# A dynamic convolution with the mixed kernels held still and the pixels streamed, its images pipelined, and the next norm taken into it

## The chip, the cores and the metric

The kernel runs on one core of a Trainium2 chip. The time is the device time of one execution in microseconds (us). The core has a matrix engine (TensorE, PE in the profile; its weight loads are PEld), a vector engine (DVE), a scalar engine (ACT), GpSimd (POOL) and a queue that issues transfers (SP). Each engine runs its own instructions in order; they wait for each other by semaphores.

## The reference, cut to what matters

The network has four layers on 16 images of 64 channels and 32 x 32 pixels. Each layer normalises over the channels, adds a mixer's output to the state, normalises over the channels again and adds a mixture of experts. The change touches the mixer of the last layer, a convolution whose 3 x 3 kernel is mixed anew for each image, and the norm behind it:

```
pooled = x.mean(axis=(2, 3))
att    = sigmoid(pooled @ att_w.T)                    # 16 images x 4 kernels
agg_w  = einsum('bk,koipq->boipq', att, weight)       # a 64 x 64 x 3 x 3 kernel for each image
agg_b  = att @ bias
out    = conv3x3(x, agg_w, pad 1) + agg_b
inv    = gamma / sqrt(run_var + 1e-5)
out    = relu((out - run_mean) * inv + beta)
```

`x` is the normed state, and `out` is added to the state. Then `(t - mean) / sqrt(var + 1e-5)` over the 64 channels of each pixel gives the input of the experts.

## The kernel before, in words

`state` and `normed` lie in SBUF with 128 pixels on the partitions, 8 tiles of 128 pixels to an image and 64 channels to a tile. The program is a row of stages one behind the other; between two of them all engines meet. The last five are the experts of layer 2 of 4 (`image_experts`), a linear attention, the experts of layer 3, `dynamic_conv` (L1884) and the experts of layer 4. The stages of layers 1 and 2 ahead of them take most of the time and are not touched.

`dynamic_conv` first loads its weights (one block on SP), sets the padded image to zero and computes the batch norm's factors (L1931 to L1937). Then a hardware loop over the 16 images runs on each engine. For one image, POOL copies its 8 tiles twice side by side into `stage` (L1954). PE sums the pixels with a column of ones (L1965, 16 records) and transposes the tiles to channels on partitions (L1971). ACT copies the transposed image three times into the padded `image`, once for each horizontal shift (L2003): the shifts 0 and 1 on the two halves of the partitions, so that one product over 128 rows does two taps, shift 2 by itself with 64 rows. PE multiplies the pooled sum with the attention weights (L1976), ACT takes the sigmoid (L2008). DVE mixes four kernels of 6 x 64 columns into `mix_w` (L2025, L2027) and the biases into `shift`. PE then convolves (L1985): for each of 8 tiles 6 products, the 128 pixels of the image as the stationary operand and the 64 output channels of `mix_w` as the moving one; an f32 product is two records in the profile, so that is 96 records for an image. DVE scales the result (L2041), adds the shift (L2044) and adds the rectified sum to `state` (L2045). All tiles exist once, so an image's convolution waits for its own weights, and the next image's pooling and mixing wait for this image's end.

Behind the loop `image_experts` calls `layer_norm` (L151) for the whole state in four chunks: mean (L196), centring (L201), squares on ACT (L222), variance (L205), root, reciprocal, and scaling shared by DVE and POOL (L175). Then it loads the router's weights, routes all images (from L373) and mixes the experts in `mix_for_images`, whose loop is written out image by image and already carries a norm inside it (L606 to L634).

The two lines that set the order around the change are these, on DVE and on PE:

```
dve.wait_ge(*conv_done.now(b))         # before L2041: the image's whole convolution
pe.wait_ge(*weights_ready.now(b))      # before L1985: the kernels mixed for this image
```

Of the kernel before, what the change touches and what calls it, by code (L numbers as in the profile page):

```python
# [15 lines left out]
ALU = mybir.AluOpType  # L16
# [4 lines left out]
N = H * W  # L21
P = 128
# [1860 lines left out]

def dynamic_conv(k, c, w):  # L1884

    nc = k.nc
    name, kernels, side = "dyn", 4, 3
    pairs = 2 * side
    padded = H + side - 1
    staged = k.counter("image_staged")  # L1890
    pooled = k.counter(f"{name}_pooled")
    pool_copied = k.counter(f"{name}_pool_copied")
    gate_ready = k.counter(f"{name}_gate_ready")
    gate_done = k.counter(f"{name}_gate_done")
    transposed = k.counter("image_transposed")
    image_ready = k.counter(f"{name}_image_ready", side)
    weights_ready = k.counter(f"{name}_weights_ready")
    conv_done = k.counter(f"{name}_conv_done")
    conv_taken = k.counter(f"{name}_conv_taken")
    shift_ready = k.counter(f"{name}_shift_ready")  # L1900
    steps = k.counter(f"{name}_steps", 2 * kernels + 2)
    prepared = k.counter(f"{name}_prepared", 0)
    deviation = k.counter(f"{name}_deviation")
    with ExitStack() as ctx:
        kernel_w = k.sbuf(ctx, f"{name}_kernel_w", [P, kernels, pairs, C])
        att_w = k.sbuf(ctx, f"{name}_att_w", [C, kernels])
        biases = k.sbuf(ctx, f"{name}_biases", [P, kernels, C])
        gamma, beta, run_mean, run_var, inv, offset, shift = (
            k.sbuf(ctx, f"{name}_{n}", [P, 1, C])
            for n in ("gamma", "beta", "run_mean", "run_var", "inv", "offset", "shift"))  # L1910
        stage = k.sbuf(ctx, f"{name}_stage", [P, TILES, 2, C])
        image = k.sbuf(ctx, f"{name}_image", [P, 2, padded, W])
        pool = k.sbuf(ctx, f"{name}_pool", [C, P])
        gate = k.sbuf(ctx, f"{name}_gate", [P, kernels])
        mix_w = k.sbuf(ctx, f"{name}_mix_w", [P, pairs, C])
        scaled = k.sbuf(ctx, f"{name}_scaled", [P, TILES, C])
        pool_ps = k.psum(ctx, f"{name}_pool_ps", [C, HALF])
        gate_ps = k.psum(ctx, f"{name}_gate_ps", [P, HALF])
        image_ps = k.psum(ctx, f"{name}_image_ps", [P, N])
        conv_ps = k.psum(ctx, f"{name}_conv_ps", [P, TILES, C])  # L1920
        load_constants(k, [
            (kernel_w[:], w["L3_conv_weight"]), (att_w[:], w["L3_conv_att_w"]),
            (biases[:].rearrange("p k c -> p (k c)"), w["L3_conv_bias"].partition_broadcast(P)),
            *((to[:, 0, :], w[f"L3_conv_{n}"].partition_broadcast(P)) for to, n in (
                (gamma, "gamma"), (beta, "beta"), (run_mean, "run_mean"), (run_var, "run_var")))])
        with nc.Block() as block:
            @block.vector
            def _(dve):
                step = Chain(prepared, dve)
# [3 lines left out]
                dve.wait_ge(deviation.sem, 1)  # L1933
# [3 lines left out]
                step.then(v.tensor_tensor(offset[:], beta[:], offset[:], ALU.subtract))  # L1937

            @block.scalar
            def _(act):  # L1940
                act.wait_ge(prepared.sem, 1)
                nc.scalar.activation(run_var[:], run_var[:], ACT.Sqrt).then_inc(deviation.sem, 1)
                act.wait_ge(deviation.sem, 1)
# [3 lines left out]
        @block.gpsimd  # L1947
        def _(gp):
            staged.open_with(gp)
            with gp.Fori(0, B) as b:  # L1950

                gp.wait_ge(*transposed.before(b))
                for copy in range(2):
                    last = nc.gpsimd.tensor_copy(stage[:, :, copy, :], k.normed[:, batch(b), :])  # L1954
                last.then_inc(staged.sem, 1)

        @block.tensor
        def _(pe):
            for s in (pooled, gate_ready, transposed, conv_done):
                s.open_with(pe)  # L1960
            with pe.Fori(0, B) as b:
                pe.wait_ge(*staged.now(b))
                pe.wait_ge(*pool_copied.before(b))
                for j in range(TILES):
                    last = nc.tensor.matmul(pool_ps[:, 0:1], stage[:, j, 0, :], c["ones"][:, 0:1],  # L1965
                                            start=(j == 0), stop=(j == TILES - 1))
                last.then_inc(pooled.sem, 1)

                pe.wait_ge(*image_ready.before(b))
                for j in range(TILES):  # L1970
                    last = nc.tensor.transpose(image_ps[:, j * P:j * P + P],  # L1971
                                               stage[:, j].rearrange("p a c -> p (a c)"), c["ident"][:])
                last.then_inc(transposed.sem, 1)
                pe.wait_ge(*pool_copied.now(b))
                pe.wait_ge(*gate_done.before(b))
                nc.tensor.matmul(gate_ps[:, 0:kernels], pool[:], att_w[:], start=True, stop=True).then_inc(gate_ready.sem, 1)  # L1976
                pe.wait_ge(*image_ready.now(b))
                pe.wait_ge(*weights_ready.now(b))

                pe.wait_ge(*conv_taken.before(b))  # L1980
# [11 lines left out]
        def _(act):  # L1992
            for s in (image_ready, gate_done):
                s.open_with(act)
# [549 lines left out]
```

## Time and profile before

| | |
|---|---|
| median of 3 runs | 19036.23 us (19035.01 to 19056.43) |
| profiled execution | 19036.89 us, its span 19035.1 us |
| busy over the span | PE 14005.5, PEld 8776.3, DVE 12242.0, ACT 4775.6, POOL 10360.0 us |
| mean granted clock of PE | 0.753 of full speed |

The span is the time from the first to the last instruction. Busy times of engines overlap. The granted clock is 0.5 for the low level (1.2 GHz) and 1.0 for the high one (2.4 GHz); a stretch in between had both. "L1985" is a line of the kernel above; "[2.09 <-ACT moe_mixed L544]" says that the engine idled 2.09 us before the instruction and that this ended it.

### The profile page before, as it was taken

Reading aid. Unit: us, or ns where it says so; the run is one execution under the profiler, and the core shown is the slowest. Engines: PE = TensorE matmul, PEld = TensorE weight load, DVE = VectorE, ACT = ScalarE, POOL = GpSimd, SP = SyncE. Lnnn points to the kernel's source line nnn. Section 1 sums busy time; section 2 is a strip of 40 time slices with the busy share of each in tenths; the row PEclk is TensorE's granted clock in tenths of the full one; section 3 lists DMA queues with packets and bytes.
Section 4 is the critical chain, followed back from the end, with each engine's and each line's share of the span. In section 5 each row is a group of like instructions: output and inputs, shape, how many; then the busy total and the mean of one; then the engine's idle time right before and its main releaser. Section 6 shows DMA issues by size and latency. Waiting matters only on the chain. (4 is left out here: it accounts for less than half of the span.)

```text
span 19035.1 us, 191324 instructions
## 1 busy us (share of the span) xinstructions
PE 14005.5 (74%) x60900; PEld 8776.3 (46%) x60900; DVE 12242.0 (64%) x14820; ACT 4775.6 (25%) x7426; POOL 10360.0 (54%) x10839
## 2 busy tenths in 40 slices
PE   5777767776777777677767777776777578889776
PEld 3455445443544454454435444544544334444364
DVE  2235774676567557746765675577467778888824
ACT  2422222222222222222222222222222232222313
POOL 0037776777777677767777776777677510000101
PEclk9877776776777677767767776777677689989856
DMA  1012332232223223322322232233223200000000
GB/s 36 20 31 66 87 90 57 72 95 74 60 77 97 61 68 88 90 56 73 92 73 61 78 96 60 68 86 90 56 72 93 74 8 0 0 0 0 5 2 14
DMA packets 791717, 1107.09 MB, mean 58 GB/s; under 512 B 479744, under 2 KB 587489, under 8 KB 789933
## 3 DMA queue, kind: packets, MB, share of 16 engines
q0 software_dynamic: 440320, 864.71, 16.1%
q1 hardware_dynamic: 350472, 231.19, 5.2%
q8 instruction: 441, 7.23, 0.2%
q14 instruction: 484, 3.96, 0.1%
HBM read 1048.16 MB, written 49.00 MB: 58 GB/s over the span
## 5 line engine op out<-in xcount | busy, mean ns | idle before, releaser
L1152 POOL DMA_INDIRECT def_patches<-def2a_table,def_index x3136 | 2990.4, 954 | 1127.7 <-issue 923.3
L1152 POOL DMA_INDIRECT def_patches<-def2b_table,def_index x3136 | 2973.5, 948 | 996.7 <-issue 939.4
L1798 DVE TENSOR_TENSOR def_patches<-def_patches,def_sums_ps 128x1344 f32<-128x1344 f32 (+3 forms) x1408 | 1974.7, 1402 | 2374.0 <-DMA def_patches<-def1b_table,def_index 762.2
L1294 PE MATMUL pre_ps<-pre_work,attn_value 128*32 128x128 f32 x18432 | 3257.1, 336 | 0.0
L1800 DVE TENSOR_REDUCE def_sums_ps<-def_patches 128x336 f32<-128x1344 f32 (+3 forms) x1408 | 3094.5, 2198 | 48.5
L1294 PEld LDWEIGHTS pre_ps<-pre_work,attn_value 128*32 128x32 f32 x18432 | 2270.8, 135 | 777.0 <-issue 562.2
L1539 ACT ACTIVATE pre_work<-pre_ps 128x512 f32<-128x512 f32 x2304 | 1375.8, 597 | 4301.6 <-PE pre_ps L1284 4266.4
L1284 PE MATMUL pre_ps<-ident,pre_work 128*128 128x128 f32 x9216 | 2027.9, 359 | 560.6 <-ACT pre_work L1532 531.4
L1458 PE MATMUL def_wide_ps<-def_off_w,def_image 128*128 128x98 f32 (+4 forms) x12640 | 2298.2, 318 | 3.6 <-ACT def_image L1592 3.6
L1271 PE MATMUL pre_ps<-attn_turned 64*128 64x512 bf16 x2304 | 865.9, 463 | 1850.6 <-DVE attn_low L1705 1614.5
L1705 DVE CUSTOM_DVE_ANT_0 pre_logits<-pre_ps,attn_bias 128x1024 f32<-128x1024 f32 x1152 | 1410.6, 1224 | 1179.4 <-PE pre_ps L1271 749.5
L1458 PEld LDWEIGHTS def_wide_ps<-def_off_w,def_image 128*128 128x128 f32 (+1 forms) x12640 | 1968.3, 216 | 426.0 <-issue 175.2
L1532 ACT ACTIVATE pre_work<-pre_logits,attn_low 128x1024 f32<-128x1024 f32 x1152 | 1319.5, 1145 | 3004.9 <-DVE attn_low L1705 3004.4
L1284 PEld LDWEIGHTS pre_ps<-ident,pre_work 128*128 128x128 f32 x9216 | 1304.9, 179 | 1613.4 <-issue 1456.3
L1152 POOL DMA_INDIRECT def_patches<-def1a_table,def_index x1600 | 1514.0, 946 | 622.9 <-issue 479.4
L1152 POOL DMA_INDIRECT def_patches<-def1b_table,def_index x1600 | 1526.4, 954 | 487.6 <-issue 485.8
L2410 DVE SCALAR_TENSOR_TENSOR lin_depthwise<-lin_wide,lin_depth,lin_depthwise 128x1024 f32<-128x1024 f32 x1152 | 1480.3, 1285 | 41.3
L1152 POOL DMA_INDIRECT def_patches<-def0a_table,def_index x576 | 548.2, 952 | 1505.5 <-DVE def_index L1769 1188.0
L2218 POOL COPY lin_stage<-normed 128x512 f32 x32 | 18.7, 613 | 2138.7 <-PE lin_image_ps L2230 2056.1
L2266 PE MATMUL lin_work<-lin_merged,lin_image 128*128 128x384 f32 (+1 forms) x3328 | 1161.1, 503 | 0.0
L1271 PEld LDWEIGHTS pre_ps<-attn_turned 64*128 64x128 bf16 x2304 | 134.0, 98 | 2118.5 <-DVE attn_low L1705 1801.8
L2266 PEld LDWEIGHTS lin_work<-lin_merged,lin_image 128*128 128x128 f32 (+1 forms) x3328 | 625.0, 194 | 566.3 <-issue 95.5
(306 smaller groups left out, 14959.8 us busy)
## 6 DMA issues: line engine op xcount, KB each, us to landing
attn_bias<-bias_windows SPq DMA_DIRECT2D x576, 240.0 KB
def_patches<-def2a_table,def_index POOLq DMA_INDIRECT x3136
def_patches<-def2b_table,def_index POOLq DMA_INDIRECT x3136
def_patches<-def1a_table,def_index POOLq DMA_INDIRECT x1600
def_patches<-def1b_table,def_index POOLq DMA_INDIRECT x1600
def_patches<-def0a_table,def_index POOLq DMA_INDIRECT x576
def_patches<-def0b_table,def_index POOLq DMA_INDIRECT x576
def_stage<-mid_normed SPq DMA_DIRECT2D x34, 256.0 KB
```

Source lines behind the costliest of these rows:

```text
L1152: nc.gpsimd.indirect_dma_start(patches[:, n % BUFFERS, (t - first) * s.patch:(t - first + 1) * s.patch], None, v.table[:], bass.IndirectOf ...
L1271: last = nc.tensor.matmul(front[:, halves[half]], turned[rows, 0, h // 2, t * P:t * P + P], turned[rows, 1, h // 2, halves[half]], start=T ...
L1284: last = nc.tensor.transpose(middle[:, j * P:j * P + P], probs[:, i % 2, at * P:at * P + P], c["ident"][:])
L1294: last = nc.tensor.matmul(back[lane:lane + LANE, t * P:t * P + P], value[:, at, h, :], probs_t[:, i % 2, at * P:at * P + P], start=(at == ...
L1458: nc.tensor.matmul(to, image[rows, x, first:first + ROWS, :].rearrange("c h w -> c (h w)"), s.off_w[rows, n, :], start=(n == 0), stop=False)
L1532: nc.scalar.activation(probs[:, unit % 2, :], logits[:, unit % 2, :], ACT.Exp, scale=-1.0, bias=low[:, unit:unit + 1], accum_out=row_sum[: ...
L1539: nc.scalar.activation(probs_t[:, unit % 2, halves[half]], middle, ACT.Copy).then_inc(taken.sem, 1)
L1705: v_.tensor_tensor_reduce(logits[:, unit % 2, :], front, window, -1.0, HUGE, ALU.add, ALU.min, low[:, unit:unit + 1]).then_inc(biased.sem, 1)
L1798: step.then(v_.tensor_tensor(corners, corners, over(shares, one), ALU.mult))
L1800: step.then(v_.tensor_reduce(by_tap, flat.rearrange("p (k f c) -> p k c f", f=4, c=one), AX, ALU.add))
L2266: last = nc.tensor.matmul(to[:, 0:dense], pixels, merged[rows, n, :], start=(n == 0), stop=(n == LIN_PAIRS - 1))
L2410: total = v.scalar_tensor_tensor(to, pixels, weight, to, ALU.mult, ALU.add)
```

## The change

The whole of `dynamic_conv` is rewritten, and `image_experts` leaves out its first norm in the last layer, since the convolution's loop now writes `normed` itself. What is different:

- The operands of the convolution change places. The mixed kernel, 64 columns wide, is stationary; the pixels stream past it, 512 at a time. An image has two halves of 512 pixels, each with 5 products (`DYN_PRODUCTS`) over 128 or 64 rows: three with the horizontal shifts 0 and 1 on the two halves of the partitions, one with shift 2 of two neighbouring rows (a fourth copy of the image, one row higher), one for the last tap. The halves go to the partitions 0 to 63 and 64 to 127 of one PSUM bank. The result has channels on partitions; ACT applies scale, shift and ReLU in one instruction, PE transposes it back in four pieces, and DVE adds it to the state.
- The pooled sum comes from the first of ACT's four copies (`accum_out`); the 16 summing records and DVE's copy of the sum are gone. The biases are mixed as 128 x 4 products and a sum.
- `stage`, `image`, `pool`, `gate`, `mix_w`, `shift`, `conv_ps` and `activations` exist twice, loops are written out, and each engine works on several images in a written order.
- The norm over the channels of image b - 1 runs inside the loop: mean and centring on DVE, squares and root on ACT, variance and scaling on DVE an image later.

```diff
-    layer_norm(k, f"{name}_norm", k.state, k.normed, LN_EPS)
+    if layer < 3:
+        layer_norm(k, f"{name}_norm", k.state, k.normed, LN_EPS)
...
+        image = k.sbuf(ctx, f"{name}_image", [P, 2, 2, padded, W])
+        mix_w = k.sbuf(ctx, f"{name}_mix_w", [P, 2, DYN_PRODUCTS, C])
+        conv_ps = k.psum(ctx, f"{name}_conv_ps", [P, 2, HALF])
+        back_ps = k.psum(ctx, f"{name}_back_ps", [P, HALF])
...
+                step.then(v.tensor_scalar(biases[:], biases[:], inv[:, 0:1], None, ALU.mult))
...
+            for b in range(B):                                  # POOL
+                if b >= 2:
+                    gp.wait_ge(*transposed.at(b - 1))
                 for copy in range(2):
+                    last = nc.gpsimd.tensor_copy(stage[:, b % 2, :, copy, :], k.normed[:, tiles(b), :])
...
+            def turn(b):                                        # PE
+                pe.wait_ge(*staged.at(b + 1))
+                if b >= 1:
+                    pe.wait_ge(*image_ready.at(4 * b))
                 for j in range(TILES):
                     last = nc.tensor.transpose(image_ps[:, j * P:j * P + P],
+                                               stage[:, b % 2, j].rearrange("p a c -> p (a c)"), c["ident"][:])
+            def attend(b):
+                pe.wait_ge(*pooled.at(b + 1))
...
+                nc.tensor.matmul(gate_ps[:, 0:kernels], pool[C:P, b % 2:b % 2 + 1].to_broadcast([C, P]), att_w[C:P, :],
+                                 start=True, stop=True).then_inc(gate_ready.sem, 1)
+            def convolve(b, half):
+                if half == 0:
+                    pe.wait_ge(*image_ready.at(4 * (b + 1)))
+                    pe.wait_ge(*weights_ready.at(b + 1))
...
+                for n in range(DYN_PRODUCTS):
+                    rows = slice(0, C if n == DYN_PRODUCTS - 1 else P)
+                    of, first = (0, n) if n < side else (1, 2 * (n - side))
+                    first += half * H // 2
+                    last = nc.tensor.matmul(conv_ps[half * C:half * C + C, b % 2, :], mix_w[rows, b % 2, n, :],
+                                            image[rows, b % 2, of, first:first + H // 2, :].rearrange("c h w -> c (h w)"),
+                                            start=(n == 0), stop=(n == DYN_PRODUCTS - 1))
+            def give_back(b):
+                pe.wait_ge(*activated.at(b + 1))
...
+                for j in range(TILES // 2):
+                    last = nc.tensor.transpose(back_ps[:, j * P:j * P + P], activations[:, b % 2, j * P:j * P + P],
+                                               c["ident"][:])
+            turn(0)
+            attend(0)
+            for b in range(B):
+                if b + 1 < B:
+                    turn(b + 1)
+                convolve(b, 0)
+                if b + 1 < B:
+                    attend(b + 1)
+                if b >= 1:
+                    give_back(b - 1)
+                convolve(b, 1)
+            give_back(B - 1)
...
+            def place(b):                                       # ACT: four copies, the first with accum_out
+                act.wait_ge(*transposed.at(b + 1))
+                if b >= 2:
+                    act.wait_ge(*conv_done.at(b - 1))
...
+            def open_gate(b):
+                act.wait_ge(*gate_ready.at(b + 1))
...
+                nc.scalar.activation(gate[:, b % 2, :], gate_ps[:, 0:kernels], ACT.Sigmoid,
+                                     scale=1.0 / N).then_inc(gate_done.sem, 1)
+            def activate(b):
+                act.wait_ge(*conv_done.at(b + 1))
+                act.wait_ge(*shift_ready.at(b + 1))
...
+                nc.scalar.activation(activations[:, b % 2, :], conv_ps[:, b % 2, :], ACT.Relu,
+                                     bias=shift[:, b % 2:b % 2 + 1], scale=inv[:, 0:1]).then_inc(activated.sem, 1)
+            place(0)
+            open_gate(0)
+            for b in range(B + 2):
+                if 1 <= b <= B:
+                    activate(b - 1)
+                if b + 1 < B:
+                    place(b + 1)
+                    open_gate(b + 1)
+                if b >= 2:
+                    act.wait_ge(*variance.at(b - 1))
+                    nc.scalar.activation(dev[:], var[:], ACT.Sqrt).then_inc(deviation.sem, 1)
+                if 1 <= b <= B:
+                    act.wait_ge(*centred.at(b))
+                    nc.scalar.activation(squares[:], k.normed[:, tiles(b - 1), :], ACT.Square).then_inc(squared.sem, 1)
...
+            def mix(b):                                         # DVE: 4 instructions on 128 x 320, then 3 small ones
+                dve.wait_ge(*gate_done.at(b + 1))
...
+                step.then(v.tensor_tensor(by_kernel[:], biases[:], gate[:, at, :], ALU.mult))
+                step.then(v.tensor_reduce(shift[:, at:at + 1], by_kernel[:], AX, ALU.add))
+                v.tensor_tensor(shift[:, at:at + 1], shift[:, at:at + 1], offset[:], ALU.add).then_inc(shift_ready.sem, 1)
+            mix(0)
+            for b in range(B + 2):
+                if b >= 2:
+                    dve.wait_ge(*squared.at(b - 1))
+                    step.then(v.tensor_reduce(var[:], squares[:], AX, ALU.add))
+                    v.tensor_scalar(var[:], var[:], 1.0 / C, LN_EPS, ALU.mult, ALU.add).then_inc(variance.sem, 1)
+                if b + 1 < B:
+                    mix(b + 1)
+                if 1 <= b <= B:
+                    one, of_state = k.normed[:, tiles(b - 1), :], k.state[:, tiles(b - 1), :]
+                    dve.wait_ge(*returned.at(b))
...
+                    step.then(v.tensor_reduce(mean[:], of_state, AX, ALU.add))
+                    step.then(v.tensor_scalar(mean[:], mean[:], 1.0 / C, None, ALU.mult))
+                    v.tensor_tensor(one, of_state, over(mean[:], C), ALU.subtract).then_inc(centred.sem, 1)
+                if b >= 2:
+                    one = k.normed[:, tiles(b - 2), :]
+                    dve.wait_ge(*deviation.at(b - 1))
+                    step.then(v.reciprocal(inverse[:], dev[:]))
+                    v.tensor_tensor(one, one, over(inverse[:], C), ALU.mult).then_inc(scaled.sem, 1)
```

The comments after `#` are added here. The host's arrangement of the weights follows the new order of the taps; biases and the batch norm's vectors are laid out by channel on the partitions.

## Rows read from the trace of the kernel before

**Rows 1.** Windows: length, busy us (count) of PE, PEld, DVE, ACT, POOL; clock, DMA
```profile
18136.48:18808.80 672.32, 541.76 (x1952) 444.82 (x1952) 97.64 (x224) 91.86 (x96) 18.71 (x32) 0.50 0.00 0
...
18808.80:18847.84 39.04, 0.00 (x0) 0.00 (x0) 38.06 (x18) 9.23 (x6) 5.72 (x1) 0.50 0.00 0
...
17980.00:18080.00 100.00, 79.73 (x260) 35.30 (x259) 83.06 (x172) 70.51 (x87) 46.23 (x30) 0.83 0.07 13
...
18900.00:19000.00 100.00, 93.80 (x385) 44.03 (x385) 77.65 (x158) 88.06 (x104) 45.41 (x36) 1.00 0.10 19
```

**Rows 2.** Tile dyn_conv_ps: ns min/median/max, first and last start; idle us, times
```profile
L2041 DVE TENSOR_TENSOR dyn_scaled<-dyn_conv_ps,dyn_inv x16: 692/692/692, 18179.7 to 18806.5; 128x512 f32<-128x512 f32 x16
...
  PE dyn_conv_ps L1985: 451.3, 16
```

**Rows 3.** Timeline, setup and first image: start, us, engine, line, operation [idle]
```profile
18131.71 1.87 DVE L1931 MEMSET dyn_image<- 128x2176 f32 x1 [8.75 <-PEq L238]
...
18136.48 1.16 POOL L1954 COPY dyn_stage<-normed 128x512 f32 x2 [19.18 <-PEq L39]
...
18139.57 1.97 PE L1971 MATMUL dyn_image_ps<-ident,dyn_stage 128*128 128x128 f32 x8
...
18142.94 3.05 ACT L2003 ACTIVATE dyn_image<-dyn_image_ps 64x992 f32<-64x992 f32 x3
...
18146.01 1.28 ACT L2008 ACT_TABLE_LOAD   x1
...
18147.30 0.17 ACT L2008 ACTIVATE dyn_gate<-dyn_gate_ps 128x4 f32<-128x4 f32 x1
...
18147.51 0.42 DVE L2025 TENSOR_SCALAR dyn_mix_w<-dyn_kernel_w,dyn_gate 128x384 f32<-128x384 f32 x1 [7.45 <-ACT dyn_gate L2008]
...
18147.96 1.93 DVE L2027 SCALAR_TENSOR_TENSOR dyn_mix_w<-dyn_kernel_w,dyn_gate,dyn_mix_w 128x384 f32<-128x384 f32 x3
...
18149.99 29.64 PE L1985 MATMUL dyn_conv_ps<-dyn_mix_w,dyn_image 128*128 128x64 f32 x96 [7.93 <-issue]
```

**Rows 4.** Timeline, the norm's last scaling and the first load behind it
```profile
18837.72 10.12 DVE L175 TENSOR_TENSOR normed<-normed,moe_norm_inv 128x2048 f32<-128x2048 f32 x3
...
18848.11 0.49 SPq L242 DMA_DIRECT2D moe_wr<-in_L_ffn_Wr  x1
```

**Rows 5.** Timeline of TensorE, start of the last experts' mixing
```profile
18886.62 7.17 PE L514 MATMUL moe_hid<-moe_tokens,moe_w_now 65*128 65x512 f32 x8 [3.94 <-DMA moe_b_now<-in_L_ffn_b]
...
18897.91 3.70 PE L514 MATMUL moe_hid<-moe_tokens,moe_w_now 65*128 65x512 f32 x8
```

**Rows 6.** Timeline of the last experts' fused norm, one image
```profile
18908.67 0.66 PE L501 MATMUL moe_back_ps<-ident,moe_mixed 128*128 128x128 f32 x4 [0.25 <-ACT moe_mixed L544]
...
18909.16 1.04 PE L492 MATMUL moe_turned<-ident,normed 128*64 128x128 f32 x8
...
18912.76 0.68 DVE L626 TENSOR_TENSOR normed<-moe_back_ps,normed 128x512 f32<-128x512 f32 x1
...
18914.40 0.69 DVE L608 TENSOR_TENSOR normed<-normed,moe_mean 128x512 f32<-128x512 f32 x1
...
18915.13 0.63 ACT L567 ACTIVATE moe_squares<-normed 128x512 f32<-128x512 f32 x1 [2.03 <-DVE normed L608]
...
18915.66 0.67 ACT L544 ACTIVATE moe_mixed<-moe_mixed_ps,moe_b_weighted 128x512 f32<-128x512 f32 x1
```

**Rows 7.** Groups by line and shape: count, busy us, mean ns, idle before
```profile
L2035 DVE SCALAR_TENSOR_TENSOR dyn_shift<-dyn_biases,dyn_gate,dyn_shift 128x64 f32<-128x64 f32 x48 | 13.6, 284 | 1.7
...
L391 DVE TENSOR_REDUCE moe_route_pick<-moe_route_eq 16x1 f32<-16x8 f32 x2 | 0.3, 149 | 0.1
...
L1532 ACT ACTIVATION_READ_ACCUMULATOR pre_work<-pre_logits,attn_low 128x1 f32 x38 | 7.1, 187 | 0.0
```

**Rows 8.** Timeline of TensorE, the experts before the convolution, two images
```profile
17996.46 1.11 PE L501 MATMUL moe_back_ps<-ident,moe_mixed 128*128 128x128 f32 x4 [2.09 <-ACT moe_mixed L544]
...
18006.87 0.66 PE L501 MATMUL moe_back_ps<-ident,moe_mixed 128*128 128x128 f32 x4 [0.51 <-ACT moe_mixed L544]
```

More of the change, by code:

```diff
@@ L1881, in deformable_weights @@
     d["L1_conv_b5"] = a["L1_conv_b5"][None]
+DYN_KERNELS = 4
+DYN_PRODUCTS = 5
 def dynamic_conv(k, c, w):
     nc = k.nc
-    name, kernels, side = "dyn", 4, 3
-    pairs = 2 * side
+    name, kernels, side = "dyn", DYN_KERNELS, 3
     padded = H + side - 1
[L1890 to L1903, printed above, removed]
-    with ExitStack() as ctx:
[L1905 to L1917, printed above, removed]
@@ new lines, in dynamic_conv @@
+    staged, transposed, pooled, gate_ready, gate_done, image_ready, weights_ready, shift_ready = (
+        k.counter(f"{name}_{n}") for n in ("staged", "transposed", "pooled", "gate_ready", "gate_done", "image_ready",
+                                           "weights_ready", "shift_ready"))
+    conv_done, activated, returned, added, centred, squared, variance, deviation, scaled = (
+        k.counter(f"{name}_{n}") for n in ("conv_done", "activated", "returned", "added", "centred", "squared",
+                                           "variance", "deviation", "scaled"))
@@ L1977, in _ @@
-                pe.wait_ge(*image_ready.now(b))
-                pe.wait_ge(*weights_ready.now(b))
-                pe.wait_ge(*conv_taken.before(b))
-                for j in range(TILES):
-                    for n in range(pairs):
-                        y, x = divmod(n, 2)
-                        rows = slice(0, P if x == 0 else C)
-                        last = nc.tensor.matmul(
-                            conv_ps[:, j, :],
-                            image[rows, x, j * ROWS + y:j * ROWS + y + ROWS, :].rearrange("c h w -> c (h w)"),
-                            mix_w[rows, n, :], start=(n == 0), stop=(n == pairs - 1))
@@ L2010, in _ @@
         @block.vector
         def _(dve):
[L2012 to L2022 removed]
+            v = nc.vector
@@ L2031, in _ @@
                 mixed.then_inc(weights_ready.sem, 1)
-                step.then(v.tensor_scalar(shift[:, 0, :], biases[:, 0], gate[:, 0:1], None, ALU.mult))
-                for n in range(1, kernels):
-                    step.then(v.scalar_tensor_tensor(shift[:, 0, :], biases[:, n], gate[:, n:n + 1], shift[:, 0, :],
-                                                     ALU.mult, ALU.add))
-                step.then(v.tensor_tensor(shift[:], shift[:], inv[:], ALU.mult))
-                v.tensor_tensor(shift[:], shift[:], offset[:], ALU.add).then_inc(shift_ready.sem, 1)
@@ L2053, in dynamic_conv_weights @@
+            dve.wait_ge(*scaled.at(B))
+            step.end()
+    for counter in (staged, transposed, pooled, gate_ready, gate_done, weights_ready, shift_ready, conv_done, activated,
+                    returned, added, centred, squared, variance, deviation, scaled):
+        counter.used(B)
+    image_ready.used(4 * B)
 def dynamic_conv_weights(a, d):
```

142 lines of the change are left out of this document (70 added, 72 removed).

## The prediction

> **What bounds the kernel now.** I read the windows by stage first. The stage that the change rewrites lasts 672 us from the first staging copy to its end, with PE busy for 542 us of it and its weight loads for 445 us, at a granted clock of 0.50 throughout, the low level; the norm behind it lasts another 39 us with PE idle [rows 1]. Nothing else of the kernel is touched, so the gain can be at most these 711 us. Next comes the tile view of the accumulator: DVE's first scaling starts at 18179.7 and its sixteenth at 18806.5, so an image takes 626.8 / 15 = 41.8 us, and DVE idled 451 us in 16 waits for the convolution: PE is on the path and DVE is not [rows 2]. The timeline of the first image shows why the rest is serial: 96 records take 29.64 us, 0.31 us each though only 64 columns stream in each, and the other 12 us go one after the other through transposes (1.97 us), copies (3.05), a table load (1.28), the sigmoid (0.17) and four mixing instructions (0.42 + 1.93) before PE may begin [rows 3].
>
> **The convolution on PE.** The 96 records become 20: 10 products of 512 streamed columns, two records each. The nearest rows are the experts' products with 512 columns: eight take 7.17 us at the low level, 0.90 each, and 3.70 us about 11.3 us later, 0.46 each [rows 5]. An image's convolution then costs 20 x 0.46 = 9.25 us at the high level or 17.9 us at the low one; these are the two ends. I take the high one. In the old stage PE loaded weights for most of its time; here it streams as in the experts, whose stage was granted 1.00 [rows 1].
>
> With it on PE: eight transposes, 1.04 us high and 1.97 low [rows 3, 6], four transposes back, 0.66 and 1.11 [rows 6, 8], and the attention product, two short records, which I put between nothing and the 0.66 of the four transposes, at 0.4. PE's turn is 1.04 + 9.25 + 0.4 + 0.66 = 11.35 us at the high level and 1.97 + 17.9 + 0.6 + 1.11 = 21.6 us at the low one.
>
> **The circle through ACT and DVE.** PE is not all that must fit into a turn. ACT's order is activate (b - 1), four copies (b + 1), sigmoid (b + 1), root, square (b - 1); the square waits for DVE's centring, and behind it on ACT stand the next activate and the next copies. DVE's order is mix (b + 1), add and centre (b - 1), so the centring waits behind the mixing, and that waits for the sigmoid. This closes a circle, whatever PE does:
>
> - sigmoid to mixing 0.04 us; mixing 128 x 320 instead of 128 x 384: in proportion (0.42 + 1.93) x 320 / 384 = 1.96, at most the old 2.38 with its gap [rows 3]. The same operation on 64 columns takes 0.284 us [rows 7], so a part of it is fixed; I take 2.14;
> - three small instructions for the shift: each between 0.149 and 0.284 us [rows 7], with gaps 0.55 to 0.95; I take 0.65;
> - add, mean, centring and square: the experts' fused norm does the same on the same shapes, from 18912.76 to 18915.76, 3.00 us; the next ACT instruction on 128 x 512 ends 0.57 us later [rows 6]: this stands for the activate;
> - four copies at 3.05 / 3 = 1.02 us; reading the accumulator adds at most the 0.187 us of its row and at least nothing [rows 3, 7]: 4.07 to 4.26, I take 4.2;
> - table load and sigmoid, 18146.01 to 18147.47: 1.46 us [rows 3].
>
> The sum is 0.04 + 2.14 + 0.65 + 3.00 + 0.57 + 4.2 + 1.46 = 12.06 us. I add 0.3 us, an estimate, for the waits that stand as instructions of their own and for POOL's two copies (1.16 us an image [rows 3]) on a busy DVE: 12.4 us. From the bounds it is 11.6 to 13.0. The root's own load is hidden behind DVE's 5 us of mixing, adding and centring; without that cover it would add 1.28 us. The variance, reciprocal and scaling of an image lie in DVE's idle time while ACT copies. PE's 11.35 us fit in beside 12.4, with 1 us to spare. Behind PE's wait for the pooled sum stand the transposes back and the second half, and these have that slack.
>
> The Trainium skill (ScalarE: Activation LUTs, section What ACT_TABLE_LOAD costs) adds to each switch of tables a drain of about 1.38 us behind the 1.283 us load. By it the sum would be some 21 us later, an estimate. The trace disagrees: the load starts at 18146.01, 0.02 us behind the copies' end, and the sigmoid 0.01 us behind the load's [rows 3].
>
> **Sum.** Setup: the zeroed image doubles, so the 1.87 us memset costs 1.87 more [rows 3], and one small instruction is added; the seven loads keep their number. POOL starts at 18138.5 instead of 18136.48. From there to the first convolution it was 13.5 us [rows 3]. The pooling records in front of the transposes go (18137.64 to 18139.57, but for 0.14: 1.8 us); the wait between transposes and copies, 1.4 us, shrinks by up to 1.3; a fourth copy and the accumulator add 1.15; the mixing saves 0.2: 11.35 us. PE has idled, so it starts at the low level. In the experts that lasted 11.3 us [rows 5]: 12.6 records, the other 7.4 at 0.46, with the attention product 15.3 us. The first activate starts at 26.7. Then 14 circles of 12.4 make 173.6. The last image needs no copies: its convolution, begun some 3.6 us before that point, ends 6.3 us after it, and activate 0.67, transposes back 0.66, add to square 3.0, variance, root, reciprocal and scaling some 3.4 follow, the four by the nearest rows (0.15 to 0.7 each, one load of 1.28): 14 in all. The stage lasts 26.7 + 173.6 + 14 = 214.3 us and ends at 18352.8.
>
> Before, the norm's last scaling ended at 18847.84 and the next load came 0.27 us later [rows 4]. As this end is the norm's too, everything behind it moves by 18847.84 - 18352.8 = 495 us. The profiled execution took 19036.89 us, 1.8 above its span and 0.7 above the median of the runs, so 19036.89 - 495 = 18542 us.
>
> **Rivals.** A, the low clock stays. For: it was 0.50 in this stage [rows 1]. Against: streaming 512 columns brought it to the high level in the experts [rows 5]. PE's 21.6 us then set the pace: 11.35 + 17.9 + 0.6 = 30 us for the first image, 15 x 21.6 and 7.5 behind the last convolution make 361 us; from 18138.5 to 18847.84 it was 709, so the gain is 348: 18689 us.
>
> B, the clock swings. PE waits twice in a turn, for the mixed weights and for the pooled sum, some 1 us in all. In the experts before the convolution PE's clock is 0.83 on average; behind an idle stretch of 2.09 us the four transposes took 1.11 us, behind 0.51 us they took 0.66 [rows 1, 8]. With transposes and first half at the low level a turn costs 1.97 + 8.95 + 0.4 + 0.66 + 4.63 = 16.6 us. That leaves PE no idle time, so the next turn would be fast again: on average 14.5, or 15 x 2.1 = 32 us more: 18574 us; if every turn were slow, 18605 us. The Trainium skill (TensorE: Matmul & The Clock Gate, section HAM oscillation — how this bites in real kernels) says that bursts with idle time between them can each start at the low clock again. The experts' rows agree for idle stretches of 2 us.
>
> C, the drain behind a table load is paid though the first image shows none: 15 x 1.4 = 21 us, 18563 us.
>
> D, the images don't overlap, so that the change doesn't do what it says. Transposes 1.97, copies 4.2, attention 0.6, sigmoid 1.5, mixing 2.14, convolution 17.9, activate 0.67, back 1.11, norm 3.6 make 33.7 us an image: 16 x 33.7 + 10 = 549, 18877 us. Against it: two buffers of every tile, and no wait on the same image's end.
>
> E, the other side: the streamed records are dear, as their 512 pixels are read through a window of the padded image. At the low level the stage breaks even at 16 x (3.68 + 20 r) = 709 - 19, r = 1.97 us a record; at 2.2 us it would take 74 us more than before, 19110 us. Against: 0.46 and 0.90 us for as many columns [rows 5], and the window's rows lie behind one another.
>
> **How the numbers follow.** A measurement can tell 0.2%, 38 us, from no change. The forecast has 0.60, B 0.19, A 0.10, C 0.04, D 0.04, E 0.03. Only E is slower; no case lies within 38 us: faster 0.97, same 0, slower 0.03. The range begins where the circle vanishes and PE's 11.35 us at the high level bound it with a quicker start (15 x 1.05 = 16 us and some 6 off: 18520) and ends just behind B with every turn slow (18610). Forecast, B and C make 0.83; A, D and E are left out.
>
> **What the new profile would show.** Right: some 12.4 us from one activate to the next; squares that start as soon as DVE has centred, activates directly behind them though the convolution has ended earlier; 20 records of about 0.46 us an image; a granted clock above 0.9 after the first image; no stage of 39 us between the convolution and the router's loads. Wrong: turns of 21 us with PE never idle (A), transposes of 1.9 us in every second image (B), a gap between load and sigmoid (C). What would make the forecast wrong above all is a PE that doesn't fit beside the circle.

## The result, and the profile of the kernel after

The kernel after takes 18544.71 us (median of 4 runs, 18508.92 to 18560.42), the kernel before 19035.62 us (4 runs, 19033.69 to 19056.43). The ratio is 0.9738, with a 95% interval of 0.9726 to 0.9750: 491 us less, where 495 were forecast. The profiled execution after took 18547.02 us, 2.5 above its span of 18544.5.

That the whole agrees within 3 us says less than it seems. The tile views of the first tensor that the stage loads and of the router's weights, which the next stage loads first, mark where the stage begins and ends (x count: ns of one, first and last start); the first pair is the kernel before, the second the kernel after.

```profile
L242 SPq DMA_DIRECT2D dyn_kernel_w<-in_L_conv_weight x1: 344/344/344, 18123.2 to 18123.2; - x1
L242 SPq DMA_DIRECT2D moe_wr<-in_L_ffn_Wr x4: 487/493/525, 77.4 to 18848.1; - x4
```

```profile
L242 SPq DMA_DIRECT2D dyn_kernel_w<-in_L_conv_weight x1: 344/344/344, 18138.7 to 18138.7; - x1
L242 SPq DMA_DIRECT2D moe_wr<-in_L_ffn_Wr x4: 487/494/526, 77.3 to 18356.4; - x4
```

The stage took 724.9 us before and takes 217.7 after: 507.2 less, 12 more than the forecast. But it also begins 15.5 us later in this execution, though nothing ahead of it was changed, and what follows it takes 188.1 instead of 187.0. So 507.2 - 15.5 - 1.1 = 490.6, the difference of the spans. The windows of the stage after, cut at GpSimd's first staging copy, the first convolution, the first activate (ScalarE's scale, shift and ReLU of an image), the fifteenth and the router's load, answer to [rows 1] (length, busy us and count of PE, PEld, DVE, ACT, POOL; granted clock; DMA).

```profile
18139.00:18150.86 11.86, 0.00 (x0) 0.00 (x0) 4.57 (x7) 0.20 (x1) 0.00 (x0) 0.50 0.21 56
18150.86:18162.50 11.64, 4.49 (x19) 3.67 (x19) 2.61 (x6) 7.66 (x11) 5.08 (x8) 0.50 0.00 0
18162.50:18174.71 12.21, 12.21 (x23) 3.43 (x24) 2.70 (x9) 2.02 (x3) 0.00 (x0) 0.78 0.00 0
18174.71:18342.54 167.83, 160.58 (x484) 56.83 (x484) 87.84 (x206) 112.52 (x150) 15.18 (x24) 0.99 0.00 1
18342.54:18356.38 13.84, 7.25 (x22) 2.22 (x20) 9.57 (x21) 3.32 (x8) 0.00 (x0) 0.85 0.00 0
```

In the fourth line are 14 of 16 images, 12.0 us each: TensorE is busy for 160.58 of 167.83 us at a granted clock of 0.99, where it was 0.50 before. The norm's own window of 39.04 us is gone; its last scaling and the load behind it follow the last image ([rows 4] before):

```profile
18355.20 0.69 DVE L2113 TENSOR_TENSOR normed<-normed,dyn_inverse 128x512 f32<-128x512 f32 x1
18356.38 0.49 SPq L242 DMA_DIRECT2D moe_wr<-in_L_ffn_Wr  x1
```

Two images of the timeline show the pace (start, us, engine, line, operation, idle time and what ended it). First one in the stretch from 18175 to 18241, in which TensorE has no gap:

```profile
18203.58 0.17 ACT L2041 ACTIVATE dyn_gate<-dyn_gate_ps 128x4 f32<-128x4 f32 x1
18203.78 0.39 DVE L2081 TENSOR_SCALAR dyn_mix_w<-dyn_kernel_w,dyn_gate 128x320 f32<-128x320 f32 x1 [5.24 <-ACT dyn_gate L2041]
...
18206.23 0.16 DVE L2090 TENSOR_TENSOR dyn_shift<-dyn_shift,dyn_offset 128x1 f32<-128x1 f32 x1
18206.31 0.68 DVE L2103 TENSOR_TENSOR state<-dyn_back_ps,state 128x512 f32<-128x512 f32 x1
...
18208.68 0.63 ACT L2065 ACTIVATE dyn_squares<-normed 128x512 f32<-128x512 f32 x1 [3.40 <-DVE normed L2108]
18208.85 4.65 PE L1990 MATMUL dyn_conv_ps<-dyn_image,dyn_mix_w 128*64 128x512 f32 x10
...
18209.21 0.76 ACT L2049 ACTIVATE dyn_activations<-dyn_conv_ps,dyn_shift,dyn_inv 128x512 f32<-128x512 f32 x1
...
18210.00 1.02 ACT L2031 ACTIVATE dyn_image<-dyn_image_ps 64x1024 f32<-64x1024 f32 x1
...
18214.16 1.28 ACT L2041 ACT_TABLE_LOAD   x1
...
18215.45 0.17 ACT L2041 ACTIVATE dyn_gate<-dyn_gate_ps 128x4 f32<-128x4 f32 x1
```

From sigmoid to sigmoid it is 11.87 us. The square waits 3.40 us on ScalarE for VectorE's centring, and the activate starts right behind the square: this is the circle of the prediction. Ten records of 512 columns take 4.65 us, 0.465 each (0.46 was read from [rows 5]). Later, with GpSimd's copies beside it:

```profile
18254.35 1.17 POOL L1959 COPY dyn_stage<-normed 128x512 f32<-128x512 f32 x2 [10.98 <-PE dyn_image_ps L1969]
18254.54 0.43 DVE L2090 TENSOR_TENSOR dyn_shift<-dyn_shift,dyn_offset 128x1 f32<-128x1 f32 x1
...
18259.86 0.38 PE L1977 MATMUL dyn_gate_ps<-dyn_att_w,dyn_pool 64*128 64x4 f32 x2 [0.90 <-ACT dyn_image L2031]
```

Here the shift's last sum takes 0.43 us instead of 0.16, the image 12.15, and TensorE has begun to wait, 0.90 us before the attention product. The intervals between activates are, in order, 11.55, 11.07, 11.88, 11.88, 12.32, 12.24, 12.15, 12.14, 12.15, 12.15, 12.67, 11.88, 11.88, 11.87 and 6.64 us. That leaves three things to tell apart: a circle that paces the loop, TensorE's own work (11.07 us in a turn without a gap), and GpSimd's copies.

### The profile page after: what moved, and what is told of

The parts are those of the page before. It is cut to its first block and busy times, and to the rows that moved or that the text cites. A ratio compares the mean times of both kernels' runs of the same rounds, so it can differ in the third digit from the quotient of the medians.

```text
span 18544.5 us, 188107 instructions
## 1 busy us (share of the span) xinstructions
PE 13684.8 (74%) x59492; PEld 8420.2 (45%) x59492; DVE 12216.1 (66%) x14819; ACT 4799.3 (26%) x7494; POOL 10355.8 (56%) x10838
```

## The experiments

All are read by the same marks. "Start" is the stage's first load, "stage" the time from it to the router's load, "activates" the time from the first to the sixteenth activate (in the kernel before from the first to the sixteenth scaling), "clock" the granted clock in that window.

| kernel | start | stage | activates | clock |
|---|---|---|---|---|
| before | 18123.2 | 724.9 | 626.8 | 0.50 |
| after | 18138.7 | 217.7 | 174.5 | 0.99 |
| after, once more | 18132.0 | 217.6 | 174.5 | 0.99 |
| norm apart | 18119.0 | 241.8 | 164.8 | 1.00 |
| square late | 18148.2 | 207.4 | 164.8 | 1.00 |
| halves alternating | 18119.0 | 211.6 | 172.8 | 0.82 |
| square late, halves alternating | 18124.4 | 166.7 | 127.4 | 0.92 |
| one image at a time | 18114.2 | 426.0 | 383.2 | 0.77 |
| pixels held | 18121.8 | 387.2 | 335.4 | 0.50 |
| staging later | 18123.6 | 214.9 | 171.7 | 1.00 |
| all three | 18172.9 | 163.5 | 124.2 | 0.92 |

**Is there a circle?** Two kernels open it. In the first the norm runs behind the loop, with the kernel's own layer norm as before.

```diff
-    if layer < 3:
+    if layer < 4:
...
-                if 1 <= b <= B:
-                    act.wait_ge(*centred.at(b))
-                    nc.scalar.activation(squares[:], k.normed[:, tiles(b - 1), :], ACT.Square).then_inc(squared.sem, 1)
...
```

> The layer norm is taken out of the loop over images and runs behind it as in the kernel before; the convolution stays pipelined with operands swapped. Measure: the time from the first to the fifteenth activate (14 images; 167.8 us in the kernel after, 11.07 us an image at first and 12.15 later), and the stage from its first load to the load of the next router's weights (217.7). Theory 1 (the later images are paced by a circle: VectorE's mix, its sums, centring, ScalarE's square, activate, copies, gate): without the square in it the circle is open, TensorE runs without a gap, 14 x 11.07 = 155 us; then about 39 us of norm less the 5 us of norm in the tail, so a stage of about 217.7 - 13 - 5 + 39 = 239. Rival 2 (the later images are slower because TensorE's clock falls or because copies on GpSimd hold VectorE back, not by the circle): 166 to 168 us as in the kernel after, stage about 251.

Measured: fourteen intervals of 11.07 or 11.08 us, 155.0 in sum, and a stage of 241.8 us. So the norm inside the loop costs the fourteen images 167.8 - 155.0 = 12.8 us, and the stage is still 24.1 us shorter with it. The second kernel keeps all work and moves the square alone:

```diff
                 if 1 <= b <= B:
                     activate(b - 1)
                 if b + 1 < B:
                     place(b + 1)
+                if b >= 2:
+                    act.wait_ge(*centred.at(b - 1))
+                    nc.scalar.activation(squares[:], k.normed[:, tiles(b - 2), :], ACT.Square).then_inc(squared.sem, 1)
+                if b + 1 < B:
                     open_gate(b + 1)
...
-                if 1 <= b <= B:
-                    act.wait_ge(*centred.at(b))
-                    nc.scalar.activation(squares[:], k.normed[:, tiles(b - 1), :], ACT.Square).then_inc(squared.sem, 1)
```

> One instruction of an image moves: ScalarE squares the centred pixels one image later, behind the copies of the following image, so that it never waits for the centring of its own turn. All work is kept. Theory 1 (circle): TensorE has no gap, first to fifteenth activate 14 x 11.07 = 155 us instead of 167.8, the tail at most 1 us longer, stage about 205 instead of 217.7. Rival 2 (pace set by clock or by contention on VectorE): 166 to 168 us, stage 216 to 219. Rival 3 (ScalarE itself is full): its work of an image, 0.7 + 4.2 + 0.8 + 1.5 + 1.4 = 8.6 us, is under 11.07, so it should not show.

Measured: again fourteen intervals of 11.07 or 11.08 us, with all of the norm in the loop; the stage takes 207.4, 2.4 more than expected, as the last interval grew from 6.64 to 9.74 us. The longest entry among ScalarE's waits from 18175 to 18280 (what waited, for what: us, times, longest) shows what was exchanged, in the kernel after first, with the entry behind it, then with the square late:

```profile
ACT dyn_squares L2065 <- DVE normed L2108: 30.1, 8, 4.9
ACT dyn_activations L2049 <- PE dyn_conv_ps L1990: 4.4, 1, 4.4
```

```profile
ACT dyn_activations L2049 <- PE dyn_conv_ps L1990: 26.3, 9, 5.0
```

ScalarE waited for VectorE's centring eight times, and now waits for the convolution nine times: the bound has moved from the circle to TensorE, which is busy throughout:

```profile
18183.09:18347.85 164.76, 164.72 (x500) 58.27 (x500) 91.63 (x214) 115.06 (x152) 18.30 (x24) 1.00 0.00 1
```

So the circle is shown, with its price: 10.3 us of the stage. The kernel after follows TensorE only in its first two intervals (11.55, 11.07), while the first image, begun at the low clock, is late; from the third on it follows the circle, and TensorE works off its backlog without a gap until 18241.

**Is TensorE's turn the bound otherwise?** Here the ten products alternate between the two halves of the image, that is between the two column halves of the array.

```diff
-                for n in range(DYN_PRODUCTS):
+                for n in products:
...
+                    for half in range(2):
...
-                convolve(b, 0)
+                convolve(b, range(0, 3))
...
-                convolve(b, 1)
+                convolve(b, range(3, DYN_PRODUCTS))
```

> Only the order of an image's ten products changes: the two halves of the image (which fill the two column halves of TensorE) alternate product by product instead of one half after the other. Where two neighbours on different column halves run side by side, an image takes TensorE about 11.07 - 4.4 = 6.7 us instead of 11.07. Theory 1 (the circle of ScalarE and VectorE paces the loop as soon as TensorE is shorter than it): the gain is small, every image at 12.0 to 12.2 us from the first on, first to fifteenth activate 168 to 171 us instead of 167.8 (the six images at 11.07 are lost to it), TensorE idle 4 to 5 us in each image and its clock perhaps down; stage 212 to 220. Rival (TensorE's work is the pace): 14 x 6.7 = 94 us, stage about 144 to 150. Rival (neighbours do not overlap): as the kernel after, 167 to 168.

Measured: fourteen intervals of 10.67 to 12.53 us, eleven of them between 11.87 and 12.46, 168.0 in sum; stage 211.6. TensorE's busy time fell from 167.18 to 128.39 us, and the pace stayed. The circle theory is borne out from the other side: shortening the engine that looks busiest gives next to nothing. The 6 us that the stage did gain are the shorter first image (7.9 us from first convolution to activate instead of 12.2) and last one (4.85 instead of 6.64).

**Both.** This kernel has the two edits above and nothing else.

> Both edits together: the square one image later (opens the circle) and the halves alternating product by product (shortens TensorE's turn). All work is kept. Theory (the circle and TensorE's turn were each the bound that hid the other): now ScalarE's own work paces an image, 0.8 + 4.2 + 0.63 + 1.45 + 1.5 = 8.6 us, TensorE's 7 us fit beside it; first to last activate 15 x 8.6 to 9.4 = 129 to 141 us against 174.5 in the kernel after, 164.8 with the square late alone and 172.8 with the halves alternating alone; stage 172 to 184 us against 217.7, 207.4 and 211.6; whole kernel some 40 us under the kernel after, less or more by what the untouched part varies. Rival (TensorE's clock falls with its idle time, and the low level sets the pace): 10 to 12 us an image, stage 195 to 215.

Measured: stage 166.7 us, first to last activate 127.4, both some 2 to 5 us under the forecast. The two edits gave 10.3 and 6.1 us alone, and 51.0 together: each bound had hidden the other. The undisturbed intervals are 8.50 us, which is ScalarE's own work, as the rows of the last experiment show. The rival's low clock came in part: the granted clock was 0.92 over the window, and one interval took 10.08 us. The whole kernel took 18479.97 us (18468.21 to 18501.32, 5 runs), a ratio of 0.970 to before (0.9686 to 0.9715), beside 18526.8 (18514.8 to 18567.77, 5 runs) and 0.9726 (0.9710 to 0.9742) for the kernel after, measured beside it. The medians differ by 47 us, near the stage's 51. It is the fastest kernel by its median, and its slowest run is faster than the other's fastest; the two intervals of the ratio still touch.

**Does the front vary?** The kernel after, unchanged:

> The kernel after once more, on the chip and in the call of the combined edit. Theory (its stage repeats, and its times differ by what the untouched part takes): stage 217 to 219 us from its first load to the router's load, 11.07 us an image at first and 12.1 to 12.2 later; the start of the stage anywhere from 18114 to 18150 us. Rival (the 15.5 us by which the stage began later in the profile of after than in that of before is an effect of the change): it begins at 18136 to 18141 us again.

Measured: stage 217.6 us, the same fifteen intervals within 0.01 us, and a start at 18132.0. Over the eleven profiles the stage starts between two ends, the first with one image at a time, the second with all three edits:

```profile
L242 SPq DMA_DIRECT2D dyn_kernel_w<-in_L_conv_weight x1: 344/344/344, 18114.2 to 18114.2; - x1
```

```profile
L242 SPq DMA_DIRECT2D dyn_kernel_w<-in_L_conv_weight x1: 345/345/345, 18172.9 to 18172.9; - x1
```

The part in front, alike in all eleven, takes from 18114 to 18173 us, a spread of 59. What follows the stage takes 185.1 to 188.1. The 15.5 us of the result lie within that spread, and the kernel after itself began 6.7 us earlier when it ran again. The traces show where the spread arises: the transfer into `after_first` starts between 2437.8 and 2454.7 us, the one that reads it back into `state` between 15132.0 and 15191.5, and from there to the stage it takes 2979 to 2988 us. So nearly all of it comes from the stages between these two transfers; what varies in them stays open.

**What do swap and overlap give apart?** One kernel keeps the kernels stationary and runs the images one by one:

```diff
-                if b + 1 < B:
-                    turn(b + 1)
+                turn(b)
+                attend(b)
                 convolve(b, 0)
-                if b + 1 < B:
-                    attend(b + 1)
-                if b >= 1:
-                    give_back(b - 1)
                 convolve(b, 1)
+                give_back(b)
...
```

> The swapped operands stay (kernels stationary, pixels streamed, 20 records of an image), but images do not overlap: each image's turn, gate, mix, convolution, return and norm run in order. This parts the two halves of the change. Serial sum of an image: turn and copies 1.1 + 4.2, gate 1.9, mix 2.1, convolution 9.3 (or 18.6 at the low clock), activate 0.8, return 0.7 to 1.4, add to scaling 3 + 0.8 + 1.4 + 2 = about 27 us at the high clock and 37 us at the low. Theory 1 (the swap gives the larger part, 42 us an image before to 27 to 37, and the overlap the rest): with TensorE busy a third to a half of the time the clock stays low, stage 24 + 16 x 37 = about 590 with a low clock, 450 with a high one, against 724.9 before (norm within) and 217.7 after. Rival (the swap alone does nearly all): stage under 300.

Measured: 25.04 and 26.15 us in turn, stage 426.0. The convolution of a serial image starts at the low clock and leaves it on the way: its twenty records take 10.7 and 11.8 us in turn, such as

```profile
18317.40 10.72 PE L1990 MATMUL dyn_conv_ps<-dyn_image,dyn_mix_w 128*64 128x512 f32 x20 [6.04 <-issue]
```

against 9.3 at the high level (twice 4.65), behind 6.04 us without work for TensorE. My low-clock case of 37 us an image did not come. The other kernel overlaps the images and holds the pixels:

```diff
-                    last = nc.tensor.matmul(conv_ps[half * C:half * C + C, b % 2, :], mix_w[rows, b % 2, n, :],
-                                            image[rows, b % 2, of, first:first + H // 2, :].rearrange("c h w -> c (h w)"),
...
+                        last = nc.tensor.matmul(conv_ps[:, b % 2, j * C:j * C + C],
+                                                image[rows, b % 2, of, first:first + ROWS, :].rearrange("c h w -> c (h w)"),
+                                                mix_w[rows, b % 2, n, :],
...
```

> The pipeline of the kernel after stays, but the pixels are the stationary operand as in the kernel before: 80 records of 64 streamed columns for an image instead of 20 of 512 (the convolution's output then lies with pixels on the partitions, while what follows still takes it as channels, so this part computes something else; amounts of work are the same). It parts overlap from swap. Theory 1 (records bound by loading 128 columns of pixels, clock stays at the low level as in the kernel before): 80 x 0.31 = 24.7 us and 3.7 for turn, attention and return = 28.4 us an image, stage about 27 + 15 x 28.4 + 26 = 480 us; swap and overlap then each bring about half or more of the 507. Theory 2 (a TensorE without idle time gets the high level whatever it streams): 80 x 0.155 + 2.1 = 14.5 us an image, stage about 265; the overlap alone would then bring over 450 of the 507.

Measured: 22.46 us an image, stage 387.2, at the low clock from end to end:

```profile
18166.00:18501.38 335.38, 335.34 (x1400) 307.10 (x1400) 89.26 (x216) 115.56 (x154) 14.05 (x24) 0.50 0.00 1
```

Theory 1 had the level right and the record wrong. Forty records in a row took 0.249 us each, where [rows 3] gave 29.64 / 96 = 0.309 at the same granted clock:

```profile
18245.85 9.96 PE L1991 MATMUL dyn_conv_ps<-dyn_mix_w,dyn_image 128*128 128x64 f32 x40
```

Why is open; before, records over 128 and over 64 rows alternate, here one in five is over 64. So the swap without overlap takes 298.9 us off, the overlap without swap 337.7 (both with the norm inside, the second with 80 records of an image instead of 96, so these are not pure parts), and together 507.2.

**What is the 0.27 us?** GpSimd waits with an image until VectorE has centred:

```diff
                     gp.wait_ge(*transposed.at(b - 1))
+                if b >= 4:
+                    gp.wait_ge(*centred.at(b - 3))
```

> GpSimd stages an image only once VectorE has centred the image three before it, so that its two copies fall behind the centring, where VectorE waits anyway; nothing else changes. Theory (the circle alone takes 11.88 us, and the 0.27 to 0.79 us above it in the images from the fifth on is VectorE held up by GpSimd's copies, 0.43 instead of 0.16 us for the shift's last sum): from the third interval between activates on, all at 11.88, and the stage 2.5 to 2.9 us shorter than 217.7. Rival (the 12.15 comes from TensorE, which waits 0.9 us before the attention product in these images): still 12.1 to 12.2, stage 217 to 218.

Measured: from the third interval on twelve of 11.87 or 11.88 us, stage 214.9, 2.8 less. The rival falls: TensorE waits here too, but 0.63 us. The copies now hold up an instruction that nobody waits for:

```profile
18264.87 1.63 POOL L1961 COPY dyn_stage<-normed 128x512 f32<-128x512 f32 x2 [10.25 <-DVE normed L2110]
18264.89 1.14 DVE L2115 TENSOR_TENSOR normed<-normed,dyn_inverse 128x512 f32<-128x512 f32 x1
```

The scaling takes 1.14 us instead of 0.69. The Trainium skill (SBUF — State Buffer, section Who interferes with whom) says that VectorE and GpSimd share a pair of ports, which is an exclusive lock, and that a VectorE instruction with two inputs in SBUF contends with a GpSimd instruction that reads SBUF. The trace agrees in kind: the small sum of 18254.54, which has two such inputs, ends at 18254.97, where the first of the two copies, half of 1.17 us, ends at 18254.94. Together with the combined edit:

> The combined edit (square one image later, halves alternating) with the later staging on top. Theory (ScalarE's own 8.5 us set the pace; the images of 8.7 to 10.1 us came behind a mix that GpSimd's copies had stretched from 1.73 to 2.30 us, after which TensorE sat idle 2.5 us and fell to the low clock): all intervals at 8.5 us, first to last activate about 124 to 125 us instead of 127.4, stage about 164 instead of 166.7. Rival (TensorE's idle time is there without the stretched mix, and the clock falls all the same): 127 us again.

Measured: 8.50 to 8.53 us in twelve intervals, 124.2 us from first to last activate, stage 163.5, the shortest. Its one run took 18524.3 us all the same, since its front was the longest of all, 18172.9: 49 us more than in the profile of the combined edit. An undisturbed image is ScalarE's alone: each of its instructions starts within 0.03 us of the end of the one before, from

```profile
18235.51 0.76 ACT L2052 ACTIVATE dyn_activations<-dyn_conv_ps,dyn_shift,dyn_inv 128x512 f32<-128x512 f32 x1
18236.29 1.02 ACT L2034 ACTIVATE dyn_image<-dyn_image_ps 64x1024 f32<-64x1024 f32 x1
...
18237.55 2.90 ACT L2038 ACTIVATE dyn_image<-dyn_image_ps 64x992 f32<-64x992 f32 x3
...
18240.47 0.63 ACT L2064 ACTIVATE dyn_squares<-normed 128x512 f32<-128x512 f32 x1
18241.12 1.28 ACT L2044 ACT_TABLE_LOAD   x1
...
18242.60 1.28 ACT L2069 ACT_TABLE_LOAD   x1
18243.90 0.21 ACT L2069 ACTIVATE dyn_dev<-dyn_var 128x8 f32<-128x8 f32 x1
18244.01 0.76 ACT L2052 ACTIVATE dyn_activations<-dyn_conv_ps,dyn_shift,dyn_inv 128x512 f32<-128x512 f32 x1
```

to the next activate, 8.50 us on. Half of the theory missed. TensorE's wait is shorter without the stretched mix (1.77 us where it was 2.52 behind one in the combined edit), but it is there, and the clock still falls:

```profile
18236.36 4.37 PE L1993 MATMUL dyn_conv_ps<-dyn_image,dyn_mix_w 128*64 128x512 f32 x12 [1.77 <-ACTq L2036]
...
18244.87 2.79 PE L1993 MATMUL dyn_conv_ps<-dyn_image,dyn_mix_w 128*64 128x512 f32 x12 [0.20 <-ACTq L2036]
```

From 18236 on the first part of the convolution takes 4.37 to 4.49 us in every second image, each time behind a wait of 1.77 us or more, and 2.79 or 2.80 in those between, behind 0.20 us or less. (The bracket names ScalarE's sequencer, ACTq, but both rows begin 0.1 us behind the end of VectorE's mixing.) This is rival B of the prediction, a swing from image to image. It costs nothing here, since ScalarE's 8.5 us cover it.

## Why the prediction came out as it did

The mechanism was right: TensorE at the high level, twenty records of 0.465 us, a norm without a stage of its own, and, from the third interval on, a loop paced by ScalarE and VectorE. The stage came out 12 us shorter than forecast, by four terms that were mis-sized, and the front hid it.

- **The circle.** Sigmoid to mixing 0.03, mixing 2.07 (2.14 in the prediction), the shift's sums 0.46 (0.65), add to square 3.00 (3.00), activate 0.69 (0.57), copies 4.16 (4.2), table load and sigmoid 1.46 (1.46): 11.87 us against 12.06. The allowance of 0.3 us was for waits and for GpSimd's copies. Waits cost nothing; the copies cost 0.26 to 0.79 us in seven of the images, 2.7 in all. The first two intervals, 11.55 and 11.07, were TensorE's. Fourteen intervals: 167.8 instead of 173.6, 5.8 less.
- **The first image.** From first convolution to first activate it took 12.2 us instead of 15.3. The step that failed is the 11.3 us of low clock taken from [rows 5]: the first ten records took 7.29 us, the next ten 4.65, so the high level came within the first half (a granted clock of 0.50 from 18162.5 to 18165, 1.00 from 18168 on). The 11.3 us were the distance from one group of records to the next, with other work between; in the trace before, the granted clock was 0.87 already from 18896.3 to 18897.9, ahead of the second group. With 0.3 more for the first convolution, 2.8 less.

```profile
18162.50 7.29 PE L1990 MATMUL dyn_conv_ps<-dyn_image,dyn_mix_w 128*64 128x512 f32 x10 [2.19 <-ACT dyn_image L2035]
...
18170.03 4.65 PE L1990 MATMUL dyn_conv_ps<-dyn_image,dyn_mix_w 128*64 128x512 f32 x10
```

- **Setup.** I kept the seven loads at their old time, since their number stayed. But most of them shrank (a vector of 64 columns became one; 646 KB in all instead of 1025), and the zeroing, which waits for them, began 6.6 us after the first load instead of 8.5. The small operations behind it shrank with their tiles. GpSimd started 12.2 us behind the first load; I had 15.3: 3.1 less. The zeroing itself was right (3.69 us, 3.74 forecast).
- **The tail** took 13.35 us instead of 14, and the load behind it 0.49 instead of 0.27.
- **What the sum took for granted** was that the part in front takes the time of the profile before. It took 15.5 us more, and over the eleven profiles it differs by up to 59. That cancelled the 12 us; the agreement of the whole within 3 us is chance.

The rivals: the low clock (A) and the images in series (D) did not come; D is now measured by itself, 414 us from the first staging copy (18126.5) to the router's load where I had 549, as its clock rose in every image. The swing (B) came once in the kernel after, as ten records of 6.34 us at 18297.20 (granted clock 0.73), not in the transposes and the first half. A wait of 0.90 us stands ahead of them, but images before had the same wait at the high level, so what set it off is not shown. Its delay moved GpSimd's copies onto the mean and the centring (0.63 and 1.04 us instead of 0.17 and 0.69): one interval of 12.67. The drain behind a table load (C) is refuted by the rows: load at 18214.16, 1.28 us, sigmoid at 18215.45. E fell with the 0.465 us. The price of a record at the low level, 0.90 us in A, B and D, was itself a little high: the eight records of [rows 5] hold a wait for a transfer, and in the first image the weight loads of successive records came 0.85 us apart.

## What to carry to other kernels

Before a loop over engines is priced, follow each wait round: the share of the busiest engine (TensorE at 96% here) did not name the bound, and a shorter TensorE alone gave 6 us, the opened circle alone 10, both 51. Read a stage's gain between marks of its own: whole runs carried 59 us of spread from a part that nobody had touched, more than any of these edits was worth. When a copy on GpSimd runs beside VectorE, put it where VectorE's delayed instruction has no one waiting.

## What I had not expected of the hardware

- TensorE without a gap for 335 us, with records of 64 columns and a load of 128 columns for each, was granted 0.50 throughout; with 512 columns and no gap it was granted 1.00; in the serial kernel, busy for 200.77 of 383.18 us, it was granted 0.77. Which of these differences decides is not shown.
- Records on alternate column halves run side by side: eight took 2.08 us in the combined edit, where ten in a row took 4.65. The Trainium skill (TensorEngine Tiling (Array Packing), section Key Properties) says that different tiles can work in parallel; the trace agrees, 0.26 us a record against 0.465:

```profile
18243.88 2.08 PE L1991 MATMUL dyn_conv_ps<-dyn_image,dyn_mix_w 128*64 128x512 f32 x8
```

  The kernel before already shows it. The experts' second product writes its two halves in alternation, and its eight records take 0.24 us each, so the shorter turn could have been priced ahead:

```profile
18910.13 1.94 PE L527 MATMUL moe_mixed_ps<-moe_act_out,moe_w_weighted 128*64 128x512 f32 x8
```

- The same program repeats its intervals to 0.01 us in another run, the clock's one fall included (12.67 and 12.68 us), while its front differs by 6.7 us.
